# Graph attention layer: the softmax of the last, short group of tiles between the steps of the group before it, and the last loop round written out

### What does this kernel compute?

```python
Wh = jnp.einsum('ni,hio->hno', x, W)
e = leaky_relu(e_l[:, row] + e_r[:, col], 0.2) + log(clip(edge_weight, 1e-08))
eT = e.T
e_max = jax.ops.segment_max(eT, col, num_segments=n)
alpha = jnp.exp(eT - e_max[col])
alpha_sum = jax.ops.segment_sum(alpha, col, num_segments=n)
alpha = alpha / (alpha_sum[col] + 1e-08)
msgs = alpha[:, :, None] * jnp.transpose(Wh, (1, 0, 2))[row]
out = jax.ops.segment_sum(msgs, col, num_segments=n)
```

### What does the change do?

The softmax becomes five functions on VectorE (`edge_scores`, `node_maxima`, `joined_maxima`, `exponents`, `take_seam`) and four on TensorE (`turn_scores`, `turn_carries`, `turn_chains`, `turn_weights`) with the same instructions as before. The loops of TensorE, VectorE and ScalarE end one round earlier; the last round of three windows (numbers 21 to 23) is written out with constants in place of the loop's register. In window 23 all parts of the last window's softmax but `turn_weights` and `take_seam` stand between the groups of 8 steps. The gathers of GpSimd and the loads of SyncE are as before.

```diff
+SCORES_AT, CARRIES_AT, CHAINS_AT = 2, 4, 5
...
-            def copy_blocks(k, i, first, n):
+            def copy_blocks(k, i, first, n, between=None):
...
+                    if between and j == (CHAINS_AT + 2) * SUB - 1:
+                        between(ROUNDS3, 0, LAST_TILES)
...
-            with act.Fori(0, ROUNDS3) as k:
+            with act.Fori(0, ROUNDS3 - 1) as k:
                 for i in range(DEPTH):
                     weights(k, i, WIN)
                     copy_blocks(k, i, 0, WIN)
-            weights(ROUNDS3, 0, LAST_TILES)
+            for i in range(DEPTH):
+                weights(ROUNDS3 - 1, i, WIN)
+                copy_blocks(ROUNDS3 - 1, i, 0, WIN, weights if i == DEPTH - 1 else None)
...
+                    if between and t // SUB in between:
+                        between[t // SUB](ROUNDS3, 0, LAST_TILES)
+
+            with pe.Fori(0, ROUNDS3 - 1) as k:
                 for i in range(DEPTH):
                     turn_window(k, i, WIN)
                     add_rows(k, i, WIN, WIN)
-            turn_window(ROUNDS3, 0, LAST_TILES)
+            for i in range(DEPTH):
+                turn_window(ROUNDS3 - 1, i, WIN)
+                add_rows(ROUNDS3 - 1, i, WIN, WIN, {SCORES_AT: turn_scores, CARRIES_AT: turn_carries, CHAINS_AT: turn_chains}
+                         if i == DEPTH - 1 else None)
+            turn_weights(ROUNDS3, 0, LAST_TILES)
             add_rows(ROUNDS3, 0, LAST_TILES, WIN)
...
+                    if between and q in between:
+                        between[q](Chain(), ROUNDS3, 0, LAST_TILES)
...
-            with dve.Fori(1, ROUNDS3) as k:
+            with dve.Fori(1, ROUNDS3 - 1) as k:
...
-            c.close(ROUNDS3 - 1)
-            c = Chain()
-            softmax(c, ROUNDS3, 0, LAST_TILES)
+            c.close(ROUNDS3 - 2)
+            for i in range(DEPTH):
+                c = Chain()
+                softmax(c, ROUNDS3 - 1, i, WIN)
+                steps_of(ROUNDS3 - 1, i, WIN, WIN, {SCORES_AT: edge_scores, SCORES_AT + 1: node_maxima, CARRIES_AT + 1: joined_maxima,
+                                                    CHAINS_AT + 1: exponents} if i == DEPTH - 1 else None)
+            take_seam(Chain(), ROUNDS3, 0, LAST_TILES)
             steps_of(ROUNDS3, 0, LAST_TILES, WIN)
```

More of the change, by code:

```diff
@@ L1393, in _, with turn_scores @@
             pe.matmul(banks[:, 0:2], zero_b[:, :], zero_b[:, 0:2], start=True, stop=True, skip_group_check=True)
-            def turn_window(k, i, n):
-                w = k * DEPTH + i
+            def turn_scores(k, i, n):
                 tiles = rows[:, i * WIN:i * WIN + n, :, DH3 + 1]
@@ L1403, in turn_window, with turn_carries @@
                 mm.then_inc(scores_turned, 1)
+            def turn_carries(k, i, n):
+                w = k * DEPTH + i
                 pe.wait_ge(carries_ready, w + 1)
@@ L1408, in turn_window, with turn_chains @@
                 mm.then_inc(carries_turned, 1)
+            def turn_chains(k, i, n):
+                w = k * DEPTH + i
                 pe.wait_ge(chains_ready, w + 1)
@@ L1414, in turn_window, with turn_weights @@
                 mm.then_inc(chains_turned, 1)
+            def turn_weights(k, i, n):
+                w = k * DEPTH + i
                 pe.wait_ge(exponents_ready, w + 1)
@@ L1424, in turn_window, with add_rows @@
                 mm.then_inc(alphas_turned, 1)
-            def add_rows(k, i, tiles, steps, first=0):
+            def turn_window(k, i, n):
+                turn_scores(k, i, n)
+                turn_carries(k, i, n)
+                turn_chains(k, i, n)
+                turn_weights(k, i, n)
+            def add_rows(k, i, tiles, steps, between=None):
                 w = k * DEPTH + i
@@ L1460, in add_rows @@
                                   start=False, stop=True, skip_group_check=True).then_inc(row_added, 1)
-            with pe.Fori(0, ROUNDS3) as k:
+                    if between and t // SUB in between:
+                        between[t // SUB](ROUNDS3, 0, LAST_TILES)
+            with pe.Fori(0, ROUNDS3 - 1) as k:
                 for i in range(DEPTH):
@@ L1988, in softmax, with edge_scores @@
             def softmax(c, k, i, n, first=False):
+                edge_scores(c, k, i, n)
+                node_maxima(c, k, i, n, first)
+                joined_maxima(c, k, i, n)
+                exponents(c, k, i, n)
+                take_seam(c, k, i, n, first)
+            def edge_scores(c, k, i, n):
                 w = k * DEPTH + i
                 right_w, dst_x = win_right[0:n, i, :, :], win_dst[0:n, i, :]
[L1992 to L1996, removed]
+                same, keep, er = same_b[0:n, :], keep_b[0:n, :], right_e[0:n, :, :]
                 dve.wait_ge(edges_loaded[i], k * 32 + 32)
@@ L2007, in softmax @@
                 c.then(dve.memset(same[:, 0:1], 0.0))
-                c.then(dve.tensor_scalar(keep[:, 0:HEADS3 * P].rearrange("p (h e) -> p h e", h=HEADS3), heads_of(same[:, 0:P]),
+                c.then(dve.tensor_scalar(keep[:, 0:HEADS3 * P].rearrange("p (h e) -> p h e", h=HEADS3), each_head(same[:, 0:P], n),
                                          0.5, 2 * BIG, ALU.subtract, ALU.mult))
@@ L2013, in softmax, with each_head, forward, backward @@
                 c.then(ins)
+            def each_head(a, n):
+                return a.rearrange("p (a e) -> p a e", a=1).to_broadcast([n, HEADS3, a.shape[-1]])
+            def forward(c, n, source):
+                for h in range(HEADS3):
+                    at = slice(h * P, (h + 1) * P)
+                    ins = dve.tensor_tensor_scan(fwd_f[0:n, at], keep_b[0:n, at], source[0:n, at], -BIG, ALU.min, ALU.max)
+                c.then(ins)
+            def backward(c, n):
+                for h in range(HEADS3):
+                    at, shifted = slice(h * P, (h + 1) * P), slice(h * P + 1, (h + 1) * P + 1)
+                    ins = dve.tensor_tensor_scan(bwd_f[0:n, at][:, ::-1], keep_b[0:n, shifted][:, ::-1], fwd_f[0:n, at][:, ::-1], -BIG,
+                                                 ALU.min, ALU.max)
+                c.then(ins)
+            def node_maxima(c, k, i, n, first=False):
+                w = k * DEPTH + i
+                er, s4, f4, b4 = right_e[0:n, :, :], score[0:n, :, :], fwd[0:n, :, :], bwd[0:n, :, :]
                 dve.wait_ge(scores_turned, w + 1)
@@ L2016, in softmax @@
                 c.then(dve.scalar_tensor_tensor(out=s4, in0=s4, scalar=SLOPE, in1=s4, op0=ALU.mult, op1=ALU.max))
-                c.then(dve.tensor_tensor(s4, s4, heads_of(win_logw[0:n, i, :]), ALU.add))
+                c.then(dve.tensor_tensor(s4, s4, each_head(win_logw[0:n, i, :], n), ALU.add))
                 if not first:
@@ L2021, in softmax, with joined_maxima @@
                     c.then(dve.tensor_copy(score[0:1, :, 0], ps_chain[0:1, at:at + HEADS3]))
[L2023 to L2038, removed]
+                forward(c, n, score_f)
                 c.then(dve.tensor_copy(carry[0:n, 0, :], f4[:, :, P - 1]))
-                backward()
+                backward(c, n)
                 c.then(dve.tensor_copy(carry[0:n, 3, :], b4[:, :, 0]))
                 dve.sem_inc(carries_ready, 1)
+            def joined_maxima(c, k, i, n):
+                w = k * DEPTH + i
                 dve.wait_ge(carries_turned, w + 1)
@@ L2053, in softmax, with exponents @@
                 dve.sem_inc(chains_ready, 1)
+            def exponents(c, k, i, n):
+                w = k * DEPTH + i
+                s4, f4, b4 = score[0:n, :, :], fwd[0:n, :, :], bwd[0:n, :, :]
                 dve.wait_ge(chains_turned, w + 1)
@@ L2056, in softmax, with take_seam @@
                 c.then(dve.tensor_tensor(f4[:, :, 0], f4[:, :, 0], ps_chain[0:n, at:at + HEADS3], ALU.max))
-                forward(fwd_f)
+                forward(c, n, fwd_f)
                 c.then(dve.tensor_tensor(f4[:, :, P - 1], f4[:, :, P - 1], ps_chain[0:n, at + HEADS3:at + 2 * HEADS3], ALU.max))
-                backward()
+                backward(c, n)
                 c.then(dve.tensor_tensor(s4, s4, b4, ALU.subtract))
                 dve.sem_inc(exponents_ready, 1)
+            def take_seam(c, k, i, n, first=False):
+                w = k * DEPTH + i
                 dve.wait_ge(alphas_turned, w + 1)
@@ L2068, in right0_of, with steps_of @@
                 return right0[0:n, w, :] if isinstance(w, int) else right0[0:n, bass.ds(w, 1), :].rearrange("p a h -> p (a h)")
-            def steps_of(k, i, tiles, steps):
+            def steps_of(k, i, tiles, steps, between=None):
                 w = k * DEPTH + i
```

### Where does the old version spend its time?

One profiled execution on the slowest core, in us unless ns is written; L12 is line 12 of the kernel. 1 busy time (PEld: TensorE's weight loads), 2 busy tenths in 40 slices (PEclk: granted clock), 3 DMA queues, 4 the chain that ended last, 5 costly groups with the idle time before them and its releaser, 6 DMA issues.

```text
span 8820.0 us, 167686 instructions
## 1 busy us (share of the span) xinstructions
PE 6004.0 (68%) x48672; PEld 5105.3 (58%) x48673; DVE 3830.5 (43%) x9102; ACT 2410.1 (27%) x7270; POOL 1701.7 (19%) x1781
## 2 busy tenths in 40 slices
PE   2777799999999789999999904343434434444346
PEld 2666687878788689999999902232222222222224
DVE  7999888888888521111122202222222222222224
ACT  3666655555555311100011101111111111111112
POOL 1000000000000100000000064444444444443430
PEclk9999999999999889999999956666666666666667
DMA  6777788888888746666666621111111111111110
GB/s 212 294 295 295 296 326 322 326 331 331 323 326 328 260 156 261 266 264 261 263 256 248 198 47 32 34 32 34 32 34 32 34 32 33 33 33 32 34 31 17
DMA packets 420634, 1542.51 MB, mean 175 GB/s; under 512 B 77499, under 2 KB 108229, under 8 KB 368588
## 3 DMA queue, kind: packets, MB, share of 16 engines
q1 hardware_dynamic: 354388, 1405.92, 42.1%
q0 software_dynamic: 58784, 129.00, 6.2%
q10 hardware_dynamic: 7186, 4.22, 0.2%
HBM read 797.39 MB, written 743.08 MB: 175 GB/s over the span
## 4 chain that ended last, share of the span: by engine, by line
PE 55%; another core or an unknown queue 18%; DVE 10%; issue 9%; ACT 3%; ACTq 2%; DMA 2%; POOL 0%; SPq 0%; DVEq 0%; POOLq 0%
PE psum L1211 20%; PE psum L1166 12%; PE psum L1458 7%; PE psum L1131 7%; PE psum L1436 5%; DVE field L1698 4%; ACT field L1081 1%; ACT field L945 1%; ACTq L931 1%; PE psum L1456 1%; DVE work L2027 1%; DVE work L2034 1%; DVE field L1691 1%; PE psum L1157 0%
## 5 line engine op out<-in xcount | busy, mean ns | idle before, releaser
L1166 PE MATMUL psum<-field 128*128 128x200 bf16 (+1 forms) x14112 | 2067.2, 273 | 54.2 <-DVE field L1698 46.0
L945 ACT COPY field<-psum x4704 | 1670.5, 417 | 1121.8 <-PE psum L1166 1020.0
L870 POOL DMA_INDIRECT field<-head_table,cmp x1563 | 1497.3, 958 | 2000.3 <-PE psum L1458 1537.6
L1211 PE MATMUL psum<-field 128*128 128x128 f32 x14406 | 1789.3, 284 | 0.0
L1211 PEld LDWEIGHTS psum<-field 128*128 128x128 f32 x14406 | 1764.7, 190 | 0.0
L1698 DVE TENSOR_TENSOR field<-field 128x1176 bf16<-128x1176 bf16 x2352 | 1651.8, 765 | 0.0
L1456 PE MATMUL psum<-zero_b 128*128 128x2 bf16 x1611 | 289.8, 180 | 1717.8 <-ACT field L1081 1303.1
L1456 PEld LDWEIGHTS psum<-zero_b 128*128 128x128 bf16 x1611 | 171.9, 107 | 1894.0 <-issue 1873.9
L1166 PEld LDWEIGHTS psum<-field 128*128 128x128 bf16 x14112 | 1056.6, 99 | 337.7 <-issue 57.1
L1081 ACT COPY field<-psum x1611 | 433.6, 269 | 2784.1 <-remote 1629.5
L2084 DVE TENSOR_SCALAR params<-iota,cmp 128x128 f32<-128x128 f32 x1616 | 340.6, 286 | 1510.1 <-PE psum L1458 1170.5
(11 more groups left out here) (316 smaller groups left out, 3740.9 us busy)
## 6 DMA issues: line engine op xcount, KB each, us to landing
adj<-field SPq DMA_DIRECT2D x1764, 400.0 KB, 4.1
field<-adj SPq DMA_DIRECT2D x294, 1600.0 KB
X<-adj SPq DMA_DIRECT2D x49, 1600.0 KB, 7.6
work<-adj SPq DMA_DIRECT2D x49, 1600.0 KB, 7.6
field<-head_table,cmp POOLq DMA_INDIRECT x1563
field<-in_edge_attr SPq DMA_DIRECT2D x4, 3072.0 KB, 23.8
head_table<-field ACTq DMA_DIRECT2D x49, 68.0 KB, 1.6
tile_rows<-field SPq DMA_DIRECT2D x1, 3328.0 KB, 19.1
```

Source lines behind the costliest of these rows:

```text
L870: pool.indirect_dma_start(out=rows3[:, (i * WIN + t) * ROW3:(i * WIN + t + 1) * ROW3], out_offset=None, in_=head_table, in_offset=bass.Ind ...
L945: act.copy(evac[:, :, bass.ds(place, HALF)], build_banks[:, bass.ds(bank, NSEG * SEG)].rearrange("p (w c) -> p w c", w=ARRAYS)).then_inc(p ...
L1166: mm = pe.matmul(build_banks[:, bass.ds(cur[j % ROUND], end - first)], hot, pr[:, first:end], start=False, stop=True, skip_group_check=True)
L1211: mm = pe.matmul(ps_y[slot], source[:, hi, :], adj_in[slot][h].rearrange("p (g c) -> p g c", c=HALF)[:, :, at:at + 2], start=(hi == 0), st ...
```

### How long did it take before?

| | |
|---|---|
| median of 3 runs | 8844.25 us (8837.06 to 8844.64) |
| profiled execution, its own time | 8821.84 us |
| its span | 8820.0 us |
| TensorE busy | 6004.0 us, 68% |
| VectorE busy | 3830.5 us, 43% |
| ScalarE busy | 2410.1 us, 27% |
| GpSimd busy | 1701.7 us, 19% |

### What was predicted before the run?

TensorE, ScalarE and VectorE were taken to hand single steps to each other and all wait for the next group's softmax. Removing 13 us and adding 4 us gave 9 us less: 8835 us, range 8800 to 8848 us.

### Faster or slower?

The edit hardly moved the run time (-0.26%).

The changed kernel takes 8818.94 us (median of 10 runs, 8807.57 to 8835.33) against 8842.12 us of the kernel before (10 runs, 8831.65 to 8849.77): ratio 0.9974, 95% interval 0.9966 to 0.9982, so 23 us or 0.26% less. Its profiled execution took 8807.57 us with a span of 8805.4 us.

What follows compares the result with a forecast made beforehand.

Steps and rivals of the forecast that it cites:

- the sign: Whole kernel: net 9 us less, 8835 us predicted.
- the range: Whole kernel: 8800 to 8848 us around a predicted 8835 us.
- the moved softmax: Last group's softmax, moved between the 64 steps ahead: of 14.2 us on the path, 13 us go.
- inserted work: Among the steps ahead: about 2 us on TensorE, 2 us for ScalarE's exponential and the node maxima, 4 us together.
- the same steps; I give it no gain: Written-out last round: it has the same steps as the loop, so no gain was booked.
- The open end of the forecast: Two straight-code groups: constant waits may shorten the crawl during gathers (single waits of 6.73 us), making the gain several times larger.
- The likeliest outcome by the forecast: Whole kernel: time within 0.2% of the kernel before, chance 0.54.
- faster by over 0.2%: Whole kernel: time lower by over 0.2%, chance 0.35.
- The way to slower: Last 27 tiles: clock 0.50 throughout without the pause, 16 us more, 8851 us; chance of slower by over 0.2% 0.11.

### Why the sign and the range held, and the account was wrong

**What was right: the moved softmax.** The forecast took the 14.2 us between the last step of the last full window and the seam row of the short one as time on the path, said that 13 us of them would go, and that 4 us would come back as inserted work, 9 us net. In the trace after, 0.52 us of the pause is left, so 13.7 us went. With the last round written out but the softmax left behind the steps, the last full window took 68.06 us on VectorE, from the row that marks its start (the seam row) to that of the next; with the softmax in between as well, on the same chip, 57.99 us. That is 10.1 us net, so 3.6 us came back, against 4. Each of these is read from one trace; how the 4 us split between TensorE and the other two engines was not measured.

**What was wrong: "the same steps; I give it no gain".** This is the step that failed: the forecast put the written-out round at nothing, and its straight code is the main cause of the measured 23 us. With only the last round of three windows written out and the softmax left where it was, the kernel took 8787.98 us against 8809.09 us on a second chip, ratio 0.9978 (0.9968 to 0.9987), 19 us less; a copy of the full change on that chip had 0.9968, 28 us less. Writing out the seven other rounds too took off another 93 us, 13.3 us a round, so it is a property of the code and no chance of one window. By these two measures straight code gave 13 to 19 us of the change's gain of 23 to 28 us, half to two thirds, and the moved softmax the rest.

What straight code saves, in numbers of the traces:
- TensorE's jump back: in the kernel before, the time from VectorE's last one-hot build for a window to the scores of the next was 54.81 us on average where TensorE's loop starts over (the third window of a round), and 51.86 and 51.83 us in the other two; with all rounds straight it was 50.45, 51.15 and 51.30 us. With TensorE's code alone straight it was 51.74 us in the third window and 51.70 us in the others. One jump costs 3.0 us, and the change has one less. By the Trainium skill, "Runtime: NRT & Kernel Launch", section "Instruction fetch mechanics", a taken branch whose target is not in the two pages of code at hand makes the engine wait for a fetch by DMA. The trace agrees: at each of the seven jumps of the kernel before, TensorE pauses for 2.6 to 3.1 us, and as the pause begins a transfer of 16,384 bytes runs on the instruction queue q8 for 0.9 to 1.3 us.
- the hand-over from ScalarE's copy to TensorE's next matmul: 0.86 us in the loop and 0.66 us in straight code, in both of which two register reads of TensorE, 0.72 us together and begun before the copy ends, are the larger part. A group of 8 steps at the full clock has two hand-overs and falls from 6.34 to 6.11 us; ScalarE's copies in a row, 0.05 us further apart in straight code, take some of it back. Written out on one engine alone, the hand-over is 0.77 to 0.81 us (TensorE) and 0.75 us (ScalarE).
- the rest of the 4.4 us that a full window gains when all rounds are straight (148.64 to 144.23 us), of which the jump is 1.0 us. Two groups outside the gathers gain 0.5 and 0.6 us, each of the two stretches with gathers some 1.0 us, and the clock comes up late less often: the stretch from the third to the fourth one-hot build took over 7 us, at a granted clock under 0.9, in 4 of 20 windows of the kernel before and in 1 of 20 with all rounds straight (10 of 20 with TensorE's alone). TensorE's code alone straight saves 27 us of the 93 and ScalarE's alone some 10. Why the rest needs both engines is open; no run separates it.

Between the traces of the kernel before and the changed kernel, the last three full windows differ by 27.0 us, and 8.7 us of that lie in the middle one (106.18 to 97.49 us), more than the 4.4 us of an average window. Its second to fourth groups before ran at granted clocks of 0.50, 0.70 and 0.60; the part beyond 4.4 us may be chance, which isn't shown: the other traces had 97.0 to 99.3 us for it, but only one trace has this window in a loop.

**The open end of the forecast.** It left room for constant waits shortening the crawl during the gathers. They hardly do: two groups with a burst of gathers take 50.88 us in the loop and 49.92 us straight. The gain came from outside the bursts as much as from inside. The range, 8800 to 8848 us, was kept wide for that reason and held 8818.94 us. The doubt was about the right code, but the mechanism was another, and the gain was 23 us where 9 us were forecast; that the range held is in part luck. The likeliest outcome by the forecast, within 0.2%, didn't come; "faster by over 0.2%" had a chance of 0.35.

**The way to slower.** The forecast feared that without the pause of the softmax the last 27 tiles would run at a clock of 0.50, for 8851 us. After the change the granted clock was 0.78 in the first 15 us of that window and 1.00 in the next 15, where before it was 0.88 in the first 15 us; the last window with everything behind it took 90.0 us against 89.6 us. The low clock at the seam lasted 6.8 us, where with the pause it had lasted 20.5 us, and it then fell again earlier, at 8746 against 8759 us; the two even out.

### What carries over to other kernels?

Where engines hand single small steps to each other, the loop itself can be a cost on the path: here register arithmetic for waits and addresses stood between one engine's result and the other's next instruction, and each jump back paused TensorE. Look for it in "issue" pieces in the chain that recur with each hand-over, and don't book "same steps, written out" as nothing; try it on all the engines of the hand-over at once, since TensorE or ScalarE alone gave some 27 or 10 us of 93. And a softmax that is small beside the steps of the window ahead can be hidden between them at a quarter of its length, 3.6 of 13.7 us here.

### What did the hardware show that was not expected?

- A loop's jump on TensorE costs 3.0 us once per round of three windows. The page has no line that names it; TensorE's timeline shows it as idle time of 2.6 to 3.1 us, put down to "issue", before the first transpose of the next round.
- While GpSimd issues a burst of 32 gathers (some 40 us), the copies on ScalarE come 4 to 7 us apart instead of 0.4 to 0.9 us, in the loop and in straight code alike, and TensorE waits with them. In the kernel before, ScalarE's timeline shows it beside the last 27 gathers:

```profile
8580.43 0.27 ACT L1081 COPY field<-psum  x1 [6.70 <-remote]
8584.68 0.27 ACT L1081 COPY field<-psum  x1 [3.97 <-issue]
8589.57 0.27 ACT L1081 COPY field<-psum  x1 [4.62 <-remote]
8595.86 0.27 ACT L1081 COPY field<-psum  x1 [6.03 <-remote]
```

  Each of these copies waits for a semaphore that TensorE raises, and the wait ends 2.8 to 5.5 us after TensorE's last matmul before it, so the delay lies between the two engines. A full window has two such bursts and takes 148.6 us, where the last full window, which has none, takes 71.1 us. That the gathers cause the delay is not shown; no run leaves them out or spreads them.
- A loop of a single round ran at the speed of straight code, with 167,155 instructions in its trace against 167,146 without the loop, so it can't be used to put a register back into the waits.
